# An audio tower on one core: the ramp's input split moved forward on GpSimd, keys expanded ahead of values, and the eighth step put in the ramp's order

### What does this kernel compute?

```python
pair = concat(x[:, 0::2], x[:, 1::2])                    # 62 rows of 512 per clip
h = layernorm(tanh(pair @ Wd.T + bd) @ Wp.T + bp) * gamma + beta
q, latent = n @ Wq, (n @ Wk + n @ Wv) @ W_down_kv        # n = layernorm(h)
k, v = latent @ W_up_k, latent @ W_up_v
h = h + softmax(clip(clip(q k / 16) * decay)) v @ Wo
u = sigmoid(n2 @ Wu + bu)                                # n2 = layernorm(h)
y_e = relu(n2 @ W1[e] + b1[e]) @ W2[e] + b2[e]           # e = 0..3
h = h + sum_i where(k >= i, u / i, 0) * y_{(pos + i - 1) % 4}   # k = clip(ceil(4 u), 1, 4)
```

### What was edited?

In the first eight steps GpSimd subtracts the next pair's rounded input directly behind y0's root, no longer behind y1's root and the norm's. Up to step 9 ScalarE expands the keys before it writes values and inverse sums. Step 7, which has only two groups of `hidden`, is run in the order of the ramp on all engines (`s <= FAST`): first projection, then other work, y0's and y1's rows late, the softmax's shift ahead of the heads' scaling. Its y rows move from bank 5 of PSUM to bank 0, so the first feed-forward unit, also in bank 0, waits until both are read.

```diff
 def y_bank(t):
-    return 5 if t >= 2 * (FAST - 1) else 7 if t % 2 and t < 8 else 0
+    return 5 if t >= 2 * FAST else 7 if t % 2 and t < 8 else 0
...
+        def next_x(s):
+            return next((p for p in range(2, PAIRS) if x_step(p) - 1 == s), None)
...
         # GpSimd, step(s)
-                ramp = s < FAST
+                ramp = s <= FAST
...
                 if y0 is not None:
                     y_norm(y0)
-                if y1 is not None and not ramp:
-                    y_norm(y1)
+                if ramp:
+                    split_x(next_x(s))
                 if not ramp:
                     hidden_lo(turned[0])
...
-                for p in range(2, PAIRS):
-                    if x_step(p) - 1 == s:
-                        split_x(p)
                 if not ramp:
+                    split_x(next_x(s))
                     hidden_lo(turned[1])
...
         # ScalarE, step(s)
-                ramp = s < FAST
+                ramp = s <= FAST
...
+                if s <= SPARSE:
+                    expand_keys(lat_pair(s))
                 if tile_in(n3):
                     act.wait_ge(v_sum, n3 + 1)
...
-                if lat_pair(s) is not None:
-                    act.wait_ge(k_sum, lat_pair(s) + 1)
-                    if s == 3:
-                        act.wait_ge(ld_small, 16 * 6)
-                    for h in range(HPQ):
-                        last = nc.scalar.activation(k_exp[:, :, :, h, :].rearrange("p m b t -> p (m b) t"),
-                                                    ps_qk.rearrange("p m (b t) -> p (m b) t", t=S), ACT.Copy, scale=headmask[:, h:h + 1])
-                    last.then_inc(k_exp_ok, 1)
+                if s > SPARSE:
+                    expand_keys(lat_pair(s))
...
         # VectorE, step(s)
-                ramp = s < FAST
+                ramp = s <= FAST
...
-                if s == FAST:
-                    scale_heads(n5)
...
-                if 4 <= s < FAST:
+                if 4 <= s <= FAST:
                     y_center(y1)
                     y_scale(y1)
...
         # TensorE: hidden(gi, ys), first_layer(i), step(s)
-                if gi >= KF * FAST:
-                    after(pe, y_cent, ys)
+                if ys > 2 * FAST:
+                    pe.wait_ge(y_cent, ys)
...
+                if i == 0:
+                    pe.wait_ge(y_cent, 2 * FAST)
...
-                ramp = s < FAST
+                ramp = s <= FAST
...
-                    hidden(turned[0], y_before(s + 1) if s == FAST else y_before(s))
+                    hidden(turned[0], y_before(s))
```

More of the change, by code:

```diff
@@ L484, in split_x @@
             def split_x(p):
+                if p is None:
+                    return
                 raw, hi, lo = x_cols(p)
@@ L660, in split_we, with expand_keys @@
                 nc.scalar.activation(we_hi[e % 2][:, part(i)], we_raw[:, part(i)], ACT.Copy).then_inc(we_hi_ok, 1)
+            def expand_keys(p):
+                if p is None:
+                    return
+                act.wait_ge(k_sum, p + 1)
+                if p == 0:
+                    act.wait_ge(ld_small, 16 * 6)
+                for h in range(HPQ):
+                    last = nc.scalar.activation(k_exp[:, :, :, h, :].rearrange("p m b t -> p (m b) t"),
+                                                ps_qk.rearrange("p m (b t) -> p (m b) t", t=S), ACT.Copy, scale=headmask[:, h:h + 1])
+                last.then_inc(k_exp_ok, 1)
             def round_second(n6):
@@ L723, in step @@
                     round_rows(turn_pair(s))
-                for p in range(2, PAIRS):
-                    if x_step(p) - 1 == s and s:
-                        split_x(p)
+                split_x(next_x(s))
                 if s == 0:
```

### Where does the old version spend its time?

One profiled execution on the slowest core, in us unless ns is written; L12 is line 12 of the kernel. 1 busy time (PEld: TensorE's weight loads), 2 busy tenths in 40 slices (PEclk: granted clock), 3 DMA queues, 4 the chain that ended last, 5 costly groups with the idle time before them and its releaser, 6 DMA issues.

```text
span 1109.1 us, 22331 instructions
## 1 busy us (share of the span) xinstructions
PE 1062.8 (96%) x8956; PEld 988.8 (89%) x8956; DVE 645.4 (58%) x1313; ACT 628.0 (57%) x1304; POOL 292.1 (26%) x352
## 2 busy tenths in 40 slices
PE   9887899999999998899999999999999999999997
PEld 8886789999999988789999999999999999999997
DVE  4677667777777777777664333236555654344333
ACT  5646667777776666676754544444444444444443
POOL 3667544445444444542210001100000000000000
PEclk9999999999999999999999999999999999999999
DMA  6121011110011004002111211141112111123111
GB/s 218 41 72 38 20 38 38 39 38 21 19 38 38 21 20 151 20 20 95 39 38 38 75 37 37 38 150 38 37 38 74 37 38 37 57 61 105 56 56 37
DMA packets 29514, 58.50 MB, mean 53 GB/s; under 512 B 3426, under 2 KB 19812, under 8 KB 28388
## 3 DMA queue, kind: packets, MB, share of 16 engines
q1 hardware_dynamic: 29412, 57.09, 15.9%
HBM read 44.89 MB, written 12.19 MB: 51 GB/s over the span
## 4 chain that ended last, share of the span: by engine, by line
PE 79%; DVE 9%; POOL 5%; ACT 3%; issue 2%; DMA 1%; DVEq 0%; SPq 0%; ACTq 0%; POOLq 0%
PE psum L1069 24%; PE psum L1070 23%; PE psum L1071 23%; PE psum L1213 2%; DVE probs L980 2%; DVE row_max L973 2%; PE psum L1241 1%; DVE fh_lo L842 1%; PE psum L1188 1%; PE psum L1279 1%; POOL x_lo L487 1%; ACT fh_hi L650 1%; POOL oT_lo L547 1%; PE psum L1325 1%; POOL h_rstd L572 1%
## 5 line engine op out<-in xcount | busy, mean ns | idle before, releaser
L842 DVE TENSOR_TENSOR fh_lo<-psum,fh_hi 128x496 fp32r<-128x496 f32 x256 | 172.5, 674 | 334.6 <-ACT fh_hi L650 334.5
L1069 PE MATMUL psum<-we_hi,fh_hi 128*128 128x256 f32 x1024 | 289.7, 283 | 3.9 <-DVE fh_lo L842 3.5
L1070 PE MATMUL psum<-we_lo,fh_hi 128*128 128x256 f32 x1024 | 288.6, 282 | 0.0
L1071 PE MATMUL psum<-we_hi,fh_lo 128*128 128x256 f32 x1024 | 288.4, 282 | 0.0
L646 ACT ACTIVATE psum<-psum,b1T 128x496 f32<-128x496 f32 x168 | 108.9, 648 | 246.1 <-PE psum L1071 246.1
L1069 PE MATMUL psum<-x_hi,we_hi 128*128 128x248 f32 (+1 forms) x688 | 231.0, 336 | 2.5 <-DVE fh_lo L842 2.5
L1070 PE MATMUL psum<-x_lo,we_hi 128*128 128x248 f32 (+1 forms) x688 | 228.2, 332 | 0.0
L1071 PE MATMUL psum<-x_hi,we_lo 128*128 128x248 f32 (+1 forms) x688 | 227.9, 331 | 0.0
L1069 PEld LDWEIGHTS psum<-we_hi,fh_hi 128*128 128x128 f32 x1024 | 194.1, 190 | 12.7 <-DVE fh_lo L842 4.9
L1070 PEld LDWEIGHTS psum<-we_lo,fh_hi 128*128 128x128 f32 x1024 | 193.9, 189 | 6.0
L1071 PEld LDWEIGHTS psum<-we_hi,fh_lo 128*128 128x128 f32 x1024 | 194.6, 190 | 0.0
(11 more groups left out here) (145 smaller groups left out, 1844.9 us busy)
## 6 DMA issues: line engine op xcount, KB each, us to landing
x_hi<-x_spill SPq DMA_DIRECT2D x21, 496.0 KB, 3.5
x_lo<-x_spill SPq DMA_DIRECT2D x21, 496.0 KB, 4.5
x_raw<-in_xT_dram SPq DMA_DIRECT2D x15, 496.0 KB, 3.5
we_raw<-in_w_dram SPq DMA_DIRECT2D x6, 1024.0 KB, 7.4
x_spill<-x_hi SPq DMA_DIRECT2D x16, 248.0 KB, 2.5
x_spill<-x_lo SPq DMA_DIRECT2D x16, 248.0 KB, 2.7
out_dram<-resid SPq DMA_DIRECT2D x16, 192.0 KB
resid<-in_w_dram SPq DMA_DIRECT2D x2, 1024.0 KB, 6.7
```

The lines of the kernel that those rows point to most:

```text
L842: nc.vector.tensor_tensor(fh_lo[:, i % SLOTS, :, 0:S], ps_f_clips(i), fh_hi[:, i % SLOTS, :, 0:S].bitcast(F32), ALU.subtract).then_inc(f_l ...
L1069: nc.tensor.matmul(dst, lhs_hi, rhs_hi, start=first, stop=False)
L1070: nc.tensor.matmul(dst, lhs_hi, rhs_lo, start=False, stop=False)
L1071: return nc.tensor.matmul(dst, lhs_lo, rhs_hi, start=False, stop=last)
```

### How fast was the old version?

| | |
|---|---|
| time, median of 3 runs | 1110.42 us (1108.87 to 1110.75) |
| profiled execution: time, span | 1110.98 us, 1109.1 us |
| PE busy, whole span | 1062.8 us (96%) |
| DVE, ACT, POOL busy, whole span | 645.4, 628.0, 292.1 us |
| PE busy from 60 to 72, 72 to 89, 89 to 109 us | 10.72, 14.59, 15.37 us |
| PE busy from 109 to 127, 127 to 146, 146 to 163 us | 14.55, 15.37, 16.52 us |
| PE busy from 180 to 200, 240 to 300 us | 20.00, 59.52 us |

### What was expected?

No engine alone bounds the first eight steps (TensorE waits on a GpSimd, VectorE, ScalarE chain); behind them TensorE is nearly solid. 3.5 us (steps 1 to 6) + 2.5 us (step 7, keys) = 6 us: 1110.4 to 1104.4 us, range 1099.5 to 1109.5.

### What happened to the run time?

New time over old: 0.9940, so faster.

The changed kernel takes 1103.68 us (median of 5 runs, 1103.21 to 1104.24) against 1110.42 us; the ratio is 0.9940, with a 95% interval of 0.9927 to 0.9952. The forecast was 1104.4 us, in the range. The profiled execution took 1103.21 us, its span is 1101.3 us (before: 1109.1 us).

A forecast was written before the change was run, and what follows sets the result against it.

The forecast's parts named there:

- The total of the forecast: Whole kernel: 3.5 + 2.5 = 6 us gained, 1110.4 to 1104.4 us; faster by over 0.2% given 0.78.
- the split's share in steps 1 to 6: Steps 1 to 6: splitting right behind y0's root readies x_lo before the next projection and unblocks hT_lo; counted 3.5 us.
- keys and eighth step: Step 7's new order and keys ahead of values: 3 us of 3.45 us TensorE idle (109 to 127 us), less 0.5 us.
- The first wait for x_lo: First of TensorE's five x_lo waits (7.8 us): said to stand ahead of the moved split, leaving 5 us within reach.
- The collision with y0's scaling on VectorE: Even steps: split meets y0's scaling instead of y1's (2.50 instead of 0.47 us); about 2 us delay eats most gain there.
- y1's reading: Behind step 7: the first feed-forward unit now waits for the late y1, a loss of 0.5 us.
- What the ramp gains: Behind step 8: nearly solid TensorE work, so the gain of the first eight steps should stay gained.
- The way to the slower side: About four steps: y0's scaling stretched 2.0 us each delays step ends, plus 2 us y1 stall: 1112.5 us; slower 0.08.
- The stall of 2 us on y1: Slower case: the first feed-forward unit stalls 2 us on y1; with the delayed steps it eats the 6 us.

### Why was the prediction right, and where its sum was wrong?

The main cause: the early split of the next input on GpSimd. A GpSimd subtract of 2.3 us that stood behind both rows' roots, on the chain that ended last or beside a VectorE instruction on it, now stands where it delays that chain by less. With the split put back and the rest of the change kept, the kernel took 1111.17 us, 0.9998 of the kernel before; with the split alone it took 1102.49 us, 0.9919 of it. The whole change measured 0.9940. The total of the forecast, 6 us, was met (1103.68 us measured, 1104.4 us forecast), but its terms were not: the split's share in steps 1 to 6 was put at 3.5 us where the traces show 5.8 to 6.6 us, keys and eighth step were put at 2.5 us where nothing shows in the time, and a loss behind the ramp had not been thought of. That the sum came within 0.7 us is luck: these errors cancelled. Leads below are how much earlier an event starts than in the kernel before.

**The first wait for x_lo was said to stand ahead of the moved split, so that 5 us of 7.8 us were in reach.** That step failed. All five waits of TensorE in the kernel before belong to steps whose split was moved; their timeline has them at (the wait in brackets):

```profile
31.08 0.55 PE L1069 MATMUL psum<-x_hi,wdT_hi 128*128 128x248 f32 x1 [2.96 <-POOL x_lo L487]
...
43.14 0.35 PE L1069 MATMUL psum<-x_hi,wdT_hi 128*128 128x248 f32 x1 [0.56 <-POOL x_lo L487]
...
57.73 0.35 PE L1069 MATMUL psum<-x_hi,wdT_hi 128*128 128x248 f32 x1 [2.66 <-POOL x_lo L487]
...
72.14 0.35 PE L1069 MATMUL psum<-x_hi,wdT_hi 128*128 128x248 f32 x1 [1.43 <-POOL x_lo L487]
...
89.67 0.35 PE L1069 MATMUL psum<-x_hi,wdT_hi 128*128 128x248 f32 x1 [0.17 <-POOL x_lo L487]
```

The split for pair 1 stands in step 0 and the first row falls in step 2, so these rows were enough to settle it. The changed kernel has none of them, though in step 2 a wait of 2.06 us for hT_lo has come up in place of the first, of 2.96 us.

**The collision with y0's scaling on VectorE was said to eat most of the gain in the even steps, which left 3.5 us for steps 1 to 6.** This is the term that was mis-sized. The collision came as forecast: that scaling took 2.44 us beside the split in step 4, where alone it takes 0.48 us. Step 4 gained nothing (the lead went from 4.64 to 4.54 us) and step 6 only 0.38 us. But the sum left out what the old place cost. In step 3 the split stood with its whole length on the chain that ended last (start, us, what), between y1's variance, from which its root is taken (`y_ve`), and the rests:

```profile
52.08 0.20 POOL y_ve L491
...
55.35 2.24 POOL x_lo L487
57.59 1.36 POOL hT_lo L500 x2
58.94 1.24 POOL we_lo L505
```

and in the changed kernel:

```profile
46.79 2.34 POOL x_lo L493
49.13 0.63 POOL hT_lo L506
49.76 0.16 POOL y_ve L497
...
52.99 1.31 POOL hT_lo L506 x2
54.30 1.30 POOL we_lo L511
```

From `y_ve` to `we_lo` the chain is 2.32 us shorter (4.54 us instead of 6.86). In its new place the split is still on the chain, but it delays y1 by only some 0.2 us: the lead is 2.54 us at the end of step 2 and 2.32 us at `y_ve`.

In step 5 the old place of the split collided with the two normalized rows (`xn`) on VectorE, and that collision went away. In the kernel before:

```profile
87.30 3.04 DVE L1014 TENSOR_SCALAR xn<-resid,h_mv,h_rstd 128x256 f32<-128x256 f32 x2 [0.59 <-POOL h_rstd L558]
```

and of the changed kernel:

```profile
83.25 0.73 DVE L1023 TENSOR_SCALAR xn<-resid,h_mv,h_rstd 128x256 f32<-128x256 f32 x2 [0.59 <-POOL h_rstd L564]
```

The 3.04 us stand on the chain that ended last. Step 3 gained 2.10 us, step 5 1.78 us. Steps 1 to 6 together gained 6.70 - 0.94 = 5.76 us in the whole change and 6.46 + 0.13 = 6.59 us with the split alone; some 0.5 us of the latter are the clock's, which was at half for about 4 us in step 2 of both other kernels. The Trainium skill (SBUF — State Buffer, Who interferes with whom) says that the ports which VectorE and GpSimd share are an exclusive lock, that a VectorE instruction with two inputs in SBUF contends there with a GpSimd instruction that reads SBUF, and that one in a two-port mode contends too. The trace agrees: the scaling, with two inputs in SBUF, started at 61.98 us beside the split and ended 0.3 us behind it, at 64.4 against 64.1 us. Whether `xn` ran in a two-port mode is not shown.

**Step 7 and the keys were said to bring 2.5 us net.** The waits went as forecast: TensorE no longer waits 2.09 us for hT_lo in step 7, and the scores no longer wait 1.61 and 1.03 us for keys. But the first feed-forward unit waits 2.2 us for y1's reading, which had been put at 0.5 us. In the trace of the whole change step 7 gains 3.40 us by GpSimd's last event in the step, in a second trace of the same code (of a kernel that differs only behind 300 us) 1.95 us, and of the lead of 10.10 us 9.00 are left at 258 us. Step 7 gains 1.31 us with the split alone too: there the kernel before goes at half the clock (granted 0.57 from 109 to 113 us), and the matmuls behind the wait for hT_lo take 3.14 us, with the split alone 1.81 us at 1.00. At 258 us, with the start taken off, the lead is 8.34 us with the split alone and 8.06 and 7.61 us in the two traces of the whole change, so the two other parts add nothing by the traces. By the measured time they add nothing that is resolved either: with split and keys and the old eighth step the kernel took 1103.71 us, 0.9930 of the kernel before; with split and eighth step and the old keys 1102.0 us, 0.9912. Whether the new eighth step is worth some tenths of a us either way stays open.

**What the ramp gains was said to stay gained, since TensorE is nearly solid behind it.** It does from about 160 us, where the lead is 9.00 us, up to 415 us. Then TensorE waits three times for oT_lo, for 1.6, 2.8 and 1.6 us, in every version, and behind some of these waits its clock falls to 1.2 GHz (granted 0.50) for 3.5 to 5.5 us. The kernel before has one such piece there, the whole change two, and its lead falls from 9.00 to 7.83 us. With the keys in their old order there is none, and the lead grows from 8.73 to 10.16 us. One piece of about 4 us is thus worth 1.2 to 1.5 us. When 30 matmuls near 300 us pushed both versions back, the one with the old keys got a piece of 5.5 us and the distance between the two vanished (0.9964 and 0.9965 of the kernel before). So the whole change (1103.68 us) can end behind its split alone (1102.49 us) without a part of it costing time: the split alone has one such piece, as the kernel before has, and keeps its lead (8.21 us at 258 us, 8.45 us at 490 us). What decides behind which of the equal waits the clock falls was not found.

**The way to the slower side**, that stretched scalings delay row sums and y1 until the step ends later than before, came about only in its second half. Steps 2, 4 and 6 gained 0.88, -0.10 and 0.38 us, so no step of the ramp ended clearly later for the stretched scaling. The stall of 2 us on y1 did come (2.2 us), without eating the gain.

### What carries over to other kernels?

Behind a small instruction that every engine waits for, look at what the in-order engine does next: a long split of 2.3 us that nobody needs before the next step may go to the idle time in the middle of the step, and here that move alone was worth about 9 us by the measured times, 1.3 us of them through a piece at half the clock that did not follow. Where that instruction stands on the chain, its length is what the move can bring: in step 3 it brought 2.1 us. When an instruction is moved that blocks another engine, write down both collisions, the new one and the one that goes away. A change of some us early in a kernel shifts every later wait in time, so a difference that comes up long after the changed place should be tried with a plain delay before it is put down to the change.

### What was not expected of the hardware?

The same wait of TensorE, 1.6 or 2.8 us long and followed by the same matmuls, was followed by half the clock in some versions and by the full clock in others: granted 0.83 from 430 to 440 us in the whole change, 1.00 in the version with old keys, 0.72 from 450 to 460 us in that version when pushed back by 3.6 us. At the start, with the same opening work, the matmuls went from 0.21 to 0.11 us apart at 11.24 us in one profiled execution and at 13.80 us in another, while the granted clock reads 1.00 for both. The Trainium skill (TensorE: Matmul & The Clock Gate, What's actually happening) says that what the chip watches runs on by itself and does not begin anew with a kernel, so that the point of transition varies, by 500 ns either way. The runs agree in that it varies, but these two lie 2.56 us apart, and none shows the reason.
